# Eight-expert feed-forward: one ScalarE function in place of sigmoid and product

### Which function is being tuned?

```python
ALPHA, LIMIT, TOP_K = 1.702, 7.0, 2       # 8 experts, 128 features in, 256 inside
gate = min(h @ W_gate + b_gate, LIMIT)
up = clip(h @ W_up + b_up, -LIMIT, LIMIT)
hidden = (up + 1) * gate * sigmoid(ALPHA * gate)
out = sum over experts of weight * (hidden @ W_down + b_down)
```

### Which lines change?

ScalarE applies Silu, x * sigmoid(x), at x = ALPHA * (LIMIT - short), which gives ALPHA times the gate times its sigmoid in one instruction. VectorE then needs one product for an expert (with the clamped up values) where it had two, and the factor 1 / ALPHA goes into the expert's weight in place of the minus sign. Sigmoid stays in use at one place: the router's "odds", once a turn. The tile sig is gone, and so is its semaphore; the waits for a tile's reuse are moved accordingly. The list of steps is another: into, up, gate, lit, clamp, hidden, down and combine stand in new places.

```diff
     "f0": [
-        (0, "norm"), (1, "into", 0), (1, "up", 0), (2, "down", 6), (1, "into", 1), (1, "clamp", 0), (1, "gate", 0),
-        (2, "combine", 6), (1, "into", 2), (1, "gate", 1), (0, "xhat"), (1, "sigmoid", 0), (0, "hT"), (1, "into", 3),
-        (1, "lit", 0), (2, "down", 7), (1, "hidden", 0), (1, "up", 1), (1, "gate", 2), (1, "down", 0),
-        (1, "sigmoid", 1), (0, "modulate"), (1, "clamp", 1), (1, "up", 2), (1, "sigmoid", 2), (1, "clamp", 2),
-        (1, "lit", 1), (1, "into", 4), (1, "gate", 3), (1, "up", 3), (1, "lit", 2), (1, "hidden", 1),
-        (1, "clamp", 3), (0, "logits"), (1, "up", 4), (1, "sigmoid", 3), (2, "combine", 7), (1, "hidden", 2),
-        (1, "into", 5), (2, "finish"), (1, "combine", 0), (1, "gate", 4), (0, "logit"), (0, "places"),
-        (1, "down", 1), (1, "gate", 5), (1, "into", 6), (1, "lit", 3), (1, "clamp", 4), (0, "odds"),
-        (1, "sigmoid", 4), (1, "up", 5), (1, "combine", 1), (1, "down", 2), (0, "weight"), (1, "hidden", 3),
-        (1, "lit", 4), (0, "weightT"), (1, "clamp", 5), (1, "gate", 6), (1, "hidden", 4), (1, "up", 6),
-        (1, "down", 3), (1, "sigmoid", 5), (1, "into", 7), (1, "lit", 5), (1, "combine", 2), (1, "clamp", 6),
-        (1, "sigmoid", 6), (1, "down", 4), (1, "gate", 7), (1, "combine", 3), (0, "weight_copy"), (0, "biases"),
-        (1, "sigmoid", 7), (1, "up", 7), (1, "hidden", 5), (1, "combine", 4), (0, "mixed"), (1, "down", 5),
-        (1, "lit", 6), (1, "clamp", 7), (1, "hidden", 6), (1, "lit", 7), (1, "combine", 5), (1, "hidden", 7)],
+        (1, "into", 0), (1, "up", 0), (0, "norm"), (1, "into", 1), (1, "gate", 0), (1, "clamp", 0), (0, "xhat"),
+        (1, "up", 1), (1, "gate", 1), (1, "lit", 0), (1, "into", 2), (1, "lit", 1), (2, "down", 6),
+        (2, "combine", 6), (2, "down", 7), (1, "up", 2), (0, "hT"), (1, "hidden", 0), (1, "gate", 2), (1, "into", 3),
+        (1, "gate", 3), (1, "into", 4), (1, "clamp", 1), (0, "modulate"), (2, "combine", 7), (1, "lit", 2),
+        (1, "gate", 4), (1, "up", 3), (2, "finish"), (1, "lit", 3), (1, "lit", 4), (0, "logits"), (1, "hidden", 1),
+        (1, "up", 4), (1, "down", 0), (1, "clamp", 2), (1, "into", 5), (1, "clamp", 3), (1, "hidden", 2),
+        (1, "combine", 0), (1, "down", 1), (1, "into", 6), (0, "logit"), (1, "gate", 5), (0, "places"),
+        (1, "hidden", 3), (0, "odds"), (1, "down", 2), (1, "combine", 1), (0, "weight"), (1, "down", 3),
+        (1, "lit", 5), (0, "weightT"), (1, "up", 5), (1, "gate", 6), (1, "up", 6), (1, "clamp", 4), (1, "hidden", 4),
+        (1, "clamp", 5), (1, "clamp", 6), (1, "combine", 2), (1, "into", 7), (1, "down", 4), (0, "weight_copy"),
+        (1, "lit", 6), (1, "combine", 3), (1, "up", 7), (1, "hidden", 5), (1, "gate", 7), (1, "lit", 7),
+        (1, "hidden", 6), (1, "combine", 4), (1, "clamp", 7), (0, "biases"), (1, "down", 5), (1, "combine", 5),
+        (1, "hidden", 7), (0, "mixed")],
...
-                self.deep(act, self.hidden_ready, turn, k, e)
+                self.deep(act, self.lit_ready, turn, k, e)
                 for c in range(self.C):
                     ins = self.nc.scalar.activation(self.short[e % self.DEEP][:, c, :], bank[:, c * TOK:(c + 1) * TOK], ACT.Relu,
                                                     bias=self.below[:, e, c:c + 1], scale=-1.0)
...
-            elif kind == "sigmoid":
+            elif kind == "lit":
                 e, = at
                 act.wait_ge(self.gates.free, shorted[e])
-                self.nc.scalar.activation(self.sig[e % self.DEEP][:, :, :], self.short[e % self.DEEP][:, :, :], ACT.Sigmoid,
-                                          bias=self.sig_bias[:, 0:1], scale=-self.ALPHA).then_inc(self.sig_ready, 1)
+                self.deep(act, self.hidden_ready, turn, k, e)
+                self.nc.scalar.activation(self.lit[e % self.DEEP][:, :, :], self.short[e % self.DEEP][:, :, :], ACT.Silu,
+                                          bias=self.lit_bias[:, 0:1], scale=-self.ALPHA).then_inc(self.lit_ready, 1)
...
-                chain.link(dve.tensor_scalar(self.minus_weight[slot][:, :, :], weight, -1.0, None, ALU.mult))
+                chain.link(dve.tensor_scalar(self.part[slot][:, :, :], weight, 1.0 / self.ALPHA, None, ALU.mult))
...
-                self.deep(dve, self.lit_ready, turn, k, e)
+                self.deep(dve, self.hidden_ready, turn, k, e)
                 dve.tensor_scalar(self.raised[e % DEEP][:, :, :], self.up_raw[e % DEEP][:, :, :], 1.0 - self.LIMIT, 1.0 + self.LIMIT,
                                   ALU.max, ALU.min).then_inc(self.clamped, 1)
-            elif kind == "lit":
+            elif kind == "hidden":
                 e, = at
                 dve.wait_ge(self.clamped, self.nth(turn, k, e))
-                dve.wait_ge(self.sig_ready, self.nth(turn, k, e))
-                dve.tensor_tensor(self.lit[e % DEEP][:, :, :], self.sig[e % DEEP][:, :, :], self.raised[e % DEEP][:, :, :],
-                                  ALU.mult).then_inc(self.lit_ready, 1)
-            elif kind == "hidden":
-                e, = at
                 dve.wait_ge(self.lit_ready, self.nth(turn, k, e))
                 self.deep(dve, self.downs.full, turn, k, e)
-
-                dve.scalar_tensor_tensor(out=self.hidden[e % DEEP][:, :, :], in0=self.short[e % DEEP][:, :, :], scalar=self.LIMIT,
-                                         in1=self.lit[e % DEEP][:, :, :], op0=ALU.subtract, op1=ALU.mult).then_inc(self.hidden_ready, 1)
+                dve.tensor_tensor(self.hidden[e % DEEP][:, :, :], self.lit[e % DEEP][:, :, :], self.raised[e % DEEP][:, :, :],
+                                  ALU.mult).then_inc(self.hidden_ready, 1)
```

More of the change, by code:

```diff
@@ L2647, in __init__ @@
         self.w_down, self.b_down = w.w_down, w.b_down
-        self.below, self.b_up, self.sig_bias = s.sb("below", [P, E, C]), s.sb("b_up", [P, E, C]), s.sb("sig_bias", [P, 1])
+        self.below, self.b_up, self.lit_bias = s.sb("below", [P, E, C]), s.sb("b_up", [P, E, C]), s.sb("lit_bias", [P, 1])
         self.logits, self.best, self.left = s.sb("logits", [P, QT, NX]), s.sb("best", [P, QT, 8]), s.sb("left", [P, QT, NX])
@@ L2653, in __init__ @@
         self.chosen, self.weight = s.sb("chosen", [P, QT, E]), s.sb("weight", [P, QT, E])
-        self.minus_weight = [s.sb(f"minus_weight{n}", [P, QT, E]) for n in range(2)]
+        self.part = [s.sb(f"part{n}", [P, QT, E]) for n in range(2)]
         self.weightT = s.sb("weightT", [E, TOK])
         self.mixed = [s.sb(f"mixed{n}", [P, QT, D]) for n in range(2)]
-        self.short, self.up_raw, self.sig, self.raised, self.lit, self.hidden = (
+        self.short, self.up_raw, self.raised, self.lit, self.hidden = (
             [s.sb(f"{name}{n}", [P, C, TOK]) for n in range(self.DEEP)]
-            for name in ("short", "up_raw", "sig", "raised", "lit", "hidden"))
+            for name in ("short", "up_raw", "raised", "lit", "hidden"))
         self.scratch = s.sb("scratch", [P, QT, D])
@@ L2663, in __init__ @@
         self.fronts, self.gates, self.ups, self.downs = Ring(s, "fronts", 1), Ring(s, "gates", 2), Ring(s, "ups", 2), Ring(s, "downs", 2)
-        (self.ahead, self.started, self.xhat_ready, self.lowered_ready, self.odds_ready, self.weight_ready, self.sig_ready,
+        (self.ahead, self.started, self.xhat_ready, self.lowered_ready, self.odds_ready, self.weight_ready,
          self.clamped, self.lit_ready, self.hidden_ready) = (s.sem(name) for name in (
-             "ahead", "started", "xhat_ready", "lowered_ready", "odds_ready", "weight_ready", "sig_ready", "clamped", "lit_ready",
+             "ahead", "started", "xhat_ready", "lowered_ready", "odds_ready", "weight_ready", "clamped", "lit_ready",
              "hidden_ready"))
@@ L2804, in begin_vector @@
         dve.memset(self.logits[:, :, :], self.FILL)
-        dve.memset(self.sig_bias[:, :], self.LIMIT * self.ALPHA)
+        dve.memset(self.lit_bias[:, :], self.LIMIT * self.ALPHA)
         dve.tensor_scalar(self.below[:, :, :], self.b_in[:, :, 0:C], -1.0, self.LIMIT, ALU.mult, ALU.add)
@@ L2886, in vector @@
                     ins = dve.scalar_tensor_tensor(out=self.mixed[slot][:, t, :], in0=bank[:, t * P:(t + 1) * P],
-                                                   scalar=self.minus_weight[slot][:, t, e:e + 1], in1=self.mixed[slot][:, t, :],
+                                                   scalar=self.part[slot][:, t, e:e + 1], in1=self.mixed[slot][:, t, :],
                                                    op0=ALU.mult, op1=ALU.add)
```

### Where does the old version spend its time?

How to read it: one execution, slowest core, us unless ns; L and a number is a source line. 1 busy time by engine, 2 the same in 40 slices (tenths; PEclk the granted TensorE clock), 3 DMA queues, 4 the chain that set the end, 5 groups by cost and what they waited for, 6 DMA issues and landing times. The chain is left out here.

```text
span 4241.6 us, 98937 instructions
## 1 busy us (share of the span) xinstructions
PE 3464.4 (82%) x35845; PEld 2417.8 (57%) x35845; DVE 3104.5 (73%) x7365; ACT 2156.4 (51%) x4430; POOL 382.2 (9%) x340
## 2 busy tenths in 40 slices
PE   5899999899899989999964456899779987677776
PEld 3555555555688856767653344566556656444444
DVE  5777777776699946666658877888568876777766
ACT  2666666666577634444433333677337761344431
POOL 1000000000000000000000001333013310100000
PEclk6999999999999979999987778999989999788888
DMA  3000000000100000000000000000000000000000
GB/s 102 3 4 4 4 4 4 5 4 4 37 0 0 0 36 2 2 2 2 2 15 0 0 23 0 16 0 0 14 6 1 0 3 0 17 3 3 3 2 20
DMA packets 30854, 36.77 MB, mean 9 GB/s; under 512 B 14456, under 2 KB 24720, under 8 KB 29200
## 3 DMA queue, kind: packets, MB, share of 16 engines
q1 hardware_dynamic: 30480, 31.55, 2.4%
HBM read 27.39 MB, written 2.18 MB: 7 GB/s over the span
## 5 line engine op out<-in xcount | busy, mean ns | idle before, releaser
L1021 DVE TENSOR_REDUCE a_row_max<-a_to_dve_bank 128x4 f32<-128x1024 f32 (+1 forms) x512 | 625.3, 1221 | 155.0 <-PE a_to_dve_bank L810 140.0
L912 ACT ACTIVATE res_arena<-a_to_act_bank 128x1024 f32<-128x1024 f32 x384 | 385.5, 1024 | 271.3 <-PE a_to_act_bank L810 130.7
L828 PE MATMUL a_to_dve_bank<-a_kT,a_qT 64*128 64x256 bf16 (+1 forms) x2560 | 216.1, 267 | 61.2 <-DVE a_row_max L1021 55.2
L3162 ACT ACTIVATE w_probs<-w_scores_bank,w_shift,w_inverse 128x128 f32<-128x128 f32 x512 | 191.8, 484 | 131.9 <-DVE w_shift L3273 131.9
L1660 ACT ACTIVATE a_probs<-a_scores_bank,a_shift 128x256 f32<-128x256 f32 (+1 forms) x512 | 211.3, 452 | 90.3 <-DVE a_shift L1717 88.8
L866 PE MATMUL a_outs<-res_arena,a_v 128*32 128x128 f32 x6144 | 252.4, 291 | 1.2 <-ACT a_featured L921 0.9
L1670 ACT COPY a_probsT<-a_turned_bank 128x512 f32<-128x512 f32 x192 | 116.6, 607 | 246.0 <-PE a_turned_bank L1584 245.9
L3190 POOL TENSOR_TENSOR w_inverse<-w_total,w_power 128x16 f32<-128x16 f32 x64 | 184.5, 2901 | 442.7 <-DVE w_total L3236 442.7
L847 PE MATMUL a_to_act_bank<-a_qT,a_kT 64*128 64x128 bf16 (+1 forms) x1792 | 206.9, 309 | 17.3 <-issue 12.1
L866 PEld LDWEIGHTS a_outs<-res_arena,a_v 128*32 128x32 f32 x6144 | 156.3, 114 | 83.9 <-issue 60.1
L903 ACT COPY a_qT<-a_to_act_bank 128x2048 bf16<-128x2048 bf16 (+1 forms) x96 | 151.7, 1581 | 64.3 <-PE a_to_act_bank L758 64.1
(11 more groups left out here) (388 smaller groups left out, 8706.6 us busy)
## 6 DMA issues: line engine op xcount, KB each, us to landing
res_gate<-gates SPq DMA_DIRECT2D x8, 1024.0 KB, 7.4
a_qT<-a_maxT SPq DMA_DIRECT2D x192, 8.0 KB
a_qT<-a_maxT SPq DMA_DIRECT2D x192, 2.0 KB
res_arena<-in_L_gate_up SPq DMA_DIRECT2D x1, 2048.0 KB
res_arena<-mod_rows SPq DMA_DIRECT2D x1, 2048.0 KB, 7.2
out<-res_x SPq DMA_DIRECT2D x1, 2048.0 KB, 8.7
cst_wmod<-in_L_wmod SPq DMA_DIRECT2D x4, 384.0 KB, 4.4
res_arena<-in_L_w SPq DMA_DIRECT2D x1, 1536.0 KB, 6.4
```

The source lines that it names most:

```text
L828: mm = pe.matmul(bank[:, c:c + w], self.qT[slot][r, row + u, qt * P:(qt + 1) * P], self.kT[slot][r, (row + u) // a.sets, 0:w], start=(u == ...
L912: to_act.emptied(self.nc.scalar.activation(self.probs[exps % 4][:, :, :].rearrange("p a q -> p (a q)"), bank[:, :], ACT.Exp, scale=self.a. ...
L1021: to_dve.emptied(dve.tensor_reduce(self.row_max[:, qt, :, row:row + units], bank[:, :].rearrange("p (a u k) -> p a u k", a=2, u=units), AX ...
L3162: ins = self.nc.scalar.activation(self.probs[t][:, c, g, :], scored[:, at_bank:at_bank + P], ACT.Exp, bias=self.shift[:, t, c, g:g + 1], s ...
```

### How long did it take before?

| what | value |
|---|---|
| time, median of 3 runs | 4241.09 us (4234.27 to 4243.06) |
| time of the profiled execution | 4243.5 us, span 4241.6 us |
| TensorE busy over the span | 82% |
| VectorE busy over the span | 73% |
| ScalarE busy over the span | 51% |
| product with the sigmoid, first and last start | 1102.4 us and 1480.1 us |
| mean of it, 128 times 128x512 | 0.685 us |
| TensorE's granted clock, 1125 to 1459 us | 1.00 |

### Did it help?

The kernel needs nearly the same time, 0.24% less.

The kernel after took 4232.36 us (median of 20 runs, 4225.66 to 4239.26), the kernel before 4243.23 us (20 runs, 4232.93 to 4249.26). The ratio is 0.9976, with a 95% interval of 0.9969 to 0.9982: faster by 0.24%, 10 us. The profiled execution of after took 4226.25 us, its span is 4224.5 us against 4241.6 us.

The account below looks back on a forecast made before the run. The prediction took TensorE to bound the changed stage, with about 14 us of idle time there as the ceiling. Taking about 9 us of it as gained, it forecast 4232 us, with a range of 4221 to 4248 us.

Parts of the forecast that it names:

- the gain it named: In the changed feed-forward stage: about 9 us of TensorE's 14 us of idle time gained.
- the ceiling: TensorE's idle time in the changed stage, the most the change could gain: about 14 us, 0.34% of the kernel.
- the 88 us of the products: VectorE work in the changed stage that was to go: 128 products of 0.686 us, 88 us in all.
- the wait for hidden: TensorE's 7.8 us in 334 waiting for VectorE's hidden in the changed stage; most of it was to go.
- the path from logits to weights: Router's path in the changed stage, to lengthen by 1.3 us because table loads sit around the odds.
- the 4.6 us wait for the weights: TensorE's wait for the router's weights, made by VectorE, 4.6 us in 334; part was to stay or grow.
- The strongest way to the other side: Changed stage: loads stall TensorE about 1.5 us a turn, 24 us over 16 turns, giving 4256 us; slower by over 0.2%: 0.14.
- the sum: The forecast's reckoning for the changed stage: about 9 us gained of TensorE's 14 us idle time, giving 4232 us.

### Why the time came out as forecast, though not where it was forecast

The forecast was 4232 us, and 4232.36 us were measured, a gain of 10 us (ratio 0.9976, 0.9969 to 0.9982). But the gain it named, 9 us in the changed stage, is not there. The agreement is chance.

**The main cause of the measured gain lies in another stage**, which gave 5.9 of the 10 us. Without the product the VectorE program is 89 instructions shorter, so the loop of layer 3's attention, eight stages on, lies at another place in it. Before, VectorE stopped for about 1.6 us behind each of that loop's three jumps back, 4.8 us in all with no engine to wait for; after, it does not, and the stage takes 454.8 us where it took 460.7 us (about 1 us of the 5.9 is more than the stops themselves and was not followed). Shown both ways: with 90 idle instructions added to the kernel after, the stage took 460.9 us again and the kernel 4243.9 us, level with before (ratio 0.9999, 0.999 to 1.0009); with 71 added to the kernel before, it took 455.0 us and the kernel became faster, 4238.8 us (ratio 0.9987, 0.9979 to 0.9996). Over eight traces the stage was long (460.7 to 460.9 us) in just the three whose loop lies where it did before, give or take two instructions, and 454.0 to 455.0 us in the other five; at a mean clock of 0.80 it took 460.66 us in one and 454.87 us in another.

**The changed stage gave 0.74 us** (403.82 to 403.08 us). The two stages make about 6.6 us of the 10. The remaining 3 to 4 us (interval about 1 to 7) are left open. Other untouched stages differ from trace to trace, roughly with how long the clock is at the lower of its two levels in them (layer 1's attention 707 us with 65 us at that level, 712 us with 84; the last stage 145 us with 39, 153 us with 57). Whether the change moves them on average was not settled. An earlier start of the later stages is neither shown nor excluded as a part of it. With their start put back by 0.78 us the kernel after kept about half of its gain (ratio 0.9989, 0.998 to 0.9998), though layer 3's attention stayed short, at 454.9 us; and 3 us of delay in the kernel before cost 3.4 us (ratio 1.0008, 0.9999 to 1.0018). In the six other kernels that were timed, the lengths of the changed stage and of layer 3's attention in the traces give the measured ratio to within 2.5 us, some above and some below. So the rest has the size of what single traces and intervals leave open.

The prediction, point by point:

- *TensorE bounds the stage; its idle time, 14 us, is the ceiling.* Right. With one step moved the stage lost 13.9 us against before and TensorE was busy 96.31 us of 97.
- *VectorE drops to about 72 us of 97, ScalarE rises to about 80 with two table loads a turn if Silu and Sigmoid don't share a table.* Right, within 3 us: 74.98 and 80.86 us, and 28 loads of 1.283 us in 334 us. (VectorE's busy time in the stage fell by 70 us, not by the 88 us of the products.) Silu takes 0.731 us, the sigmoid took 0.744 us.
- *With VectorE freed, most of the wait for hidden goes, and about 9 of the 14 us are gained.* This step failed: the changed stage gained 0.74 us. The waits for hidden and for the weights went (7.8 and 4.6 us in 334), and 12.4 us of waiting for the combine took their place. VectorE had time to spare; what counted was which of its steps stood behind a wait for ScalarE. The combine of expert 2 stood behind a clamp that waits for ScalarE, and ScalarE came late to that step, behind its two table loads. With that combine ahead of the clamps, and the same loads, TensorE's wait for it vanished, the stage took 389.95 us and the kernel 4221.3 us (ratio 0.9957, 0.9942 to 0.9973). With the old order kept, VectorE was as free (74.5 us of 97), and the stage took 404.5 us: VectorE waited 8.3 us for the odds, which stand behind a load, ahead of the weights and of one hidden, and TensorE waited for these two, 8.5 us for hidden and 6.9 us for the weights. How the cost divides between the loads and the order is open, since no run left the loads out.
- *The loads lengthen the path from logits to weights by 1.3 us, so part of the 4.6 us wait for the weights stays or grows.* It grew to 6.9 us with the old order kept. In the order of the change it is gone.
- *The strongest way to the other side: the loads hold ScalarE for 3 us and TensorE stalls about 1.5 us a turn.* Half right. They hold it for 2.8 us, and TensorE stands some 0.9 us a turn (12.4 us in 14 turns), by way of the clamp and the combine and not of the gate's and up's banks. That took back the gain and no more.
- *Nothing outside the stage was in the sum.* That was the second fault: the larger share of what was measured came from there.

### What carries over to other kernels?

Where two engines are nearly level, freeing one of them may give almost nothing (0.74 of 14 us here) as long as the steps that feed the bound engine stand behind steps that wait for a third; look in the trace after for the wait that has replaced the old one, and move that single step. Compare a change of some tenths of a per cent stage by stage before it is explained: a stage nobody touched may carry the difference. And a loop's cost can hang on how many instructions stand before it, so that a shorter program elsewhere, or useless instructions, move the time.

### What did the runs show of the hardware that was not expected?

- A jump back can stop VectorE twice: in layer 3's attention the first instruction behind it came 2.8 to 3.1 us after it in the four kernels with the long VectorE program (0.3 us in the four with the short one), and in three of those four it stopped again for 1.4 to 1.7 us a few instructions on. Only the second cost time: with the first stop alone the stage took 455.0 us, since that stop lay under a wait for TensorE. The Trainium skill ("Runtime: NRT & Kernel Launch", Instruction fetch mechanics) says that a taken branch whose target isn't in the window of instructions held forces a fetch before execution goes on. The first stop agrees with that. That the second one is a further fetch was not shown.
- Useless instructions can be nearly free: 90 memsets of 128x1, 59 ns each in the rows, made the stage 1.8 us longer, and 71 made it 1.5 us longer.
- The switch between Silu and Sigmoid cost 1.283 us a load, with no idle time worth naming ahead of it (0.2 to 0.3 us over 14 loads).
